# q and k turned by transposing transfers, and block-diagonal k as the stationary operand of the key-side scores

## The diff under test

Two transposing transfers on SyncE's queue (`turned`) write `k4` and `q4` directly from `qk_parts`; the sixteen turns on TensorE and the two copies out of PSUM are gone, and so is `qbd`. The key-side score product takes a 128-column block of `kbd` as its stationary operand and plain `q4` as its moving one, four products of 128 columns in place of one of 512. Each of the seven slots of four values has a new place, so that the two rows of the maxima lie at the same distance in every map, and one transfer writes them all into `q4`. `q4` and `kbd` have five buffers. On SyncE's queue the transfer of the maxima of batch i - 3 comes first in a step, then the two transposing transfers of batch i, a wait for k, and the four copies to `kbd`. On GpSimd the low parts are computed ahead of `x1`.

```diff
-    Q_HI, Q_MID, Q_LO = slice(0, 3), slice(3, 5), 6
-    K_HI, K_MID, K_LO = slice(0, 7, 3), slice(1, 5, 3), 2
-    MAXROW = 5 * HD
+    Q_HI, Q_MID, Q_LO = slice(0, 3), slice(4, 6), 6
+    K_HI, K_MID, K_LO = slice(2, 7, 2), slice(1, 6, 4), 0
+    HI_AT, MID_AT = 2, 5
+    MAX_SLOTS = (3, 7)
+    MAXROW, MAXSTEP = 3 * HD, 4 * HD
+    DEEP = 5
...
-        q4 = ring("q4", 2, [128, SLOTS, T], bf16)
-        k4 = ring("k4", 4, [128, SLOTS, T], bf16)
-        kbd = ring("kbd", 2, [128, MC, SLOTS, T], bf16)
-        qbd = ring("qbd", 4, [128, MC, SLOTS, T], bf16)
+        q4 = ring("q4", DEEP, [128, SLOTS, T], bf16)
+        k4 = ring("k4", 2, [128, SLOTS, T], bf16)
+        kbd = ring("kbd", DEEP, [128, MC, SLOTS, T], bf16)
...
-        turn_ps = bank[1].bitcast(bf16)
...
+            def turned(dst, n, b, s):
+
+                sp.dma_start_transpose(dst, qk_parts[b % 2][:, n, :, :, :].rearrange("t m c d -> t (m c d)")).then_inc(s[b % 2], 16)
+
             for i in range(STEPS):
-                b = i - 1
+                b = i - 3
                 if live(b):
-                    wait(sp, s1["st_ps"], upto(b - 4, SLOTS, SLOTS))
-                    if b < 4:
-                        sp.wait_ge(qbd_clear[b], 1)
-                    sp.wait_ge(s1["q4_ok"], b + 1)
+                    sp.wait_ge(s1["nmT_ok"], b + 1)
+                    sp.dma_start(q4[b % DEEP][MAXROW:128:MAXSTEP, :, :], nmT[:, :]).then_inc(max_in, 16)
+                b = i
+                if live(b):
+
+                    sp.wait_ge(s1["lo_ok"], b + 1)
+                    if b >= 2:
+                        sp.wait_ge(kbd_in[(b - 2) % DEEP], 64 * ((b - 2) // DEEP + 1))
+                    turned(k4[b % 2][:, :, :], 1, b, kT_in)
+                    wait(sp, s1["st_ps"], SLOTS * (b - DEEP + 1))
+                    turned(q4[b % DEEP][:, :, :], 0, b, qT_in)
+
+                    if b < DEEP:
+                        sp.wait_ge(kbd_clear[b], 1)
+                    sp.wait_ge(kT_in[b % 2], 16 * (b // 2 + 1))
                     for g in range(MC):
                         rows = slice(ROWS * g, ROWS * g + ROWS)
-                        sp.dma_start(qbd[b % 4][rows, g, :, :], q4[b % 2][rows, :, :]).then_inc(qbd_in[b % 4], 16)
-
-                    wait(sp, s1["s_ps"], upto(b - 2, SLOTS, SLOTS))
-                    if b < 2:
-                        sp.wait_ge(kbd_clear[b], 1)
-                    sp.wait_ge(s1["k4_ok"], b + 1)
-                    for g in range(MC):
-                        rows = slice(ROWS * g, ROWS * g + ROWS)
-                        sp.dma_start(kbd[b % 2][rows, g, :, :], k4[b % 4][rows, :, :]).then_inc(kbd_in[b % 2], 16)
-                b = i - 3
-                if live(b):
-
-                    sp.wait_ge(s1["nmT_ok"], b + 1)
-                    sp.wait_ge(qbd_in[b % 4], 64 * (b // 4 + 1))
-                    for g in range(MC):
-                        sp.dma_start(qbd[b % 4][ROWS * g + MAXROW:ROWS * g + MAXROW + 2, g, :, :],
-                                     nmT[2 * SLOTS * g:2 * SLOTS * g + 2 * SLOTS, :]).then_inc(max_in, 16)
+                        sp.dma_start(kbd[b % DEEP][rows, g, :, :], k4[b % 2][rows, :, :]).then_inc(kbd_in[b % DEEP], 16)
...
                     pool.wait_ge(s1["ve1_ok"], b + 1)
                     nc.gpsimd.tensor_tensor(rstd1[:, :], ve1[:, :], neg_half[:, 0:1], ALU.pow).then_inc(s1["rstd1_ok"], 1)
+                b = i
+                if live(b):
+
+                    pool.wait_ge(s1["mid_ok"], b + 1)
+                    v = qk_parts[b % 2]
+                    nc.gpsimd.tensor_tensor(v[:, 0, :, Q_LO, :], qk_rest[b % 2][:, 0, :, :], v[:, 0, :, MID_AT, :], ALU.subtract)
+                    nc.gpsimd.tensor_tensor(v[:, 1, :, K_LO, :], qk_rest[b % 2][:, 1, :, :], v[:, 1, :, MID_AT, :],
+                                            ALU.subtract).then_inc(s1["lo_ok"], 1)
...
-                    b = i - 1
-                    if c == 2 and live(b):
-                        act.wait_ge(s1["qT_ps"], b + 1)
-                        wait(act, s1["s_ps"], SLOTS * (b - 1))
-                        if b >= 2:
-                            act.wait_ge(qbd_in[(b - 2) % 4], 64 * ((b - 2) // 4 + 1))
-                        copy(q4[b % 2][:, :, :], turn_ps.rearrange("p (k t) -> p k t", t=T)).then_inc(s1["q4_ok"], 1)
...
+                        if b >= 2:
+                            act.wait_ge(kT_in[b % 2], 16 * (b // 2))
+                            act.wait_ge(qT_in[b % 2], 16 * (b // 2))
...
-                        dve.wait_ge(s1["kT_ps"], b + 1)
-                        wait(dve, s1["st_ps"], SLOTS * (b - 3))
-                        nc.vector.tensor_copy(k4[b % 4][:, :, :], turn_ps.rearrange("p (k t) -> p k t", t=T)).then_inc(s1["k4_ok"], 1)
...
-                            pe.wait_ge(s1["q4_ok"], b + 1)
-                            pe.wait_ge(kbd_in[b % 2], 64 * (b // 2 + 1))
+                            pe.wait_ge(qT_in[b % 2], 16 * (b // 2 + 1))
+                            pe.wait_ge(kbd_in[b % DEEP], 64 * (b // DEEP + 1))
                         wait(pe, s1["s_max"], upto(b, SLOTS, k - 1))
-                        mm(s_bank[k % 2][:, :].rearrange("q (g k) -> q g k", g=MC), q4[b % 2][:, k, :],
-                           kbd[b % 2][:, :, k, :], start=True, stop=True).then_inc(s1["s_ps"], 1)
+                        mm(s_bank[k % 2][:, :].rearrange("q (g k) -> q g k", g=MC), q4[b % DEEP][:, k, :],
+                           kbd[b % DEEP][:, :, k, :], start=True, stop=True).then_inc(s1["s_ps"], 1)
                     b, k = stream(AT_ST, i, c)
                     if live(b):
                         if k == 0:
                             pe.wait_ge(s2["kt_ok"], 1)
                             pe.wait_ge(s2["kint_ok"], 1)
-                            pe.wait_ge(s1["k4_ok"], b + 1)
-                            pe.wait_ge(qbd_in[b % 4], 64 * (b // 4 + 1))
-                            pe.wait_ge(max_in, 64 * (b + 1))
+                            pe.wait_ge(max_in, 16 * (b + 1))
                         wait(pe, s1["exp_ok"], upto(b, SLOTS, k - 1))
-                        mm(st_bank[k % 2][:, :].rearrange("k (g q) -> k g q", g=MC), k4[b % 4][:, k, :],
-                           qbd[b % 4][:, :, k, :], start=True, stop=True).then_inc(s1["st_ps"], 1)
+                        for g in range(MC):
+                            last = mm(st_bank[k % 2][:, T * g:T * g + T], kbd[b % DEEP][:, g, k, :], q4[b % DEEP][:, k, :],
+                                      start=True, stop=True)
+                        last.then_inc(s1["st_ps"], 1)
...
-                    for n, at, signal in ((0, 1, "qT_ps"), (1, 3, "kT_ps")):
-                        if c == at and live(b):
-
-                            if n == 0:
-                                pe.wait_ge(s1["lo_ok"], b + 1)
-                                wait(pe, s1["oa_ok"], 2 * (i - 5))
-                                wait(pe, s1["k4_ok"], b)
-                            else:
-                                pe.wait_ge(s1["q4_ok"], b + 1)
-                            for k in range(SLOTS):
-                                part = qk_parts[b % 2][:, n, MC * k:MC * k + MC, :, :].rearrange("t g c d -> t (g c d)")
-                                last = nc.tensor.transpose(turn_ps[:, T * k:T * k + T], part, ident_h[:, :])
-                            last.then_inc(s1[signal], 1)
```

More of the change, by code:

```diff
@@ L194, in decoder_layer_kernel @@
         half_set, ones_set = sem("half_set"), sem("ones_set")
-        qbd_clear = [sem(f"qbd_clear{n}") for n in range(4)]
-        kbd_clear = [sem(f"kbd_clear{n}") for n in range(2)]
+        kbd_clear = [sem(f"kbd_clear{n}") for n in range(DEEP)]
         lam_step, cleared = sem("lam_step"), sem("cleared")
@@ L200, in decoder_layer_kernel @@
         xT_in, x_in, c_in, cT_in = ([sem(f"{n}{i}") for i in range(2)] for n in ("xT_in", "x_in", "c_in", "cT_in"))
-        kbd_in = [sem(f"kbd_in{n}") for n in range(2)]
-        qbd_in = [sem(f"qbd_in{n}") for n in range(4)]
+        qT_in, kT_in = ([sem(f"{n}{i}") for i in range(2)] for n in ("qT_in", "kT_in"))
+        kbd_in = [sem(f"kbd_in{n}") for n in range(DEEP)]
         max_in = sem("max_in")
-        names = ("qkv_ps hi_ok v_ok rest_ok mid_ok lo_ok qT_ps q4_ok kT_ps k4_ok s_ps s_max mxh_ok mxl_ok nmT_ps nmT_ok "
+        names = ("qkv_ps hi_ok v_ok rest_ok mid_ok lo_ok s_ps s_max mxh_ok mxl_ok nmT_ps nmT_ok "
                  "st_ps exp_ok pv_ps pvs_ok oh_ps rs_ok oa_ok od_ok osq_ok oss_ok ovar_ok orstd_ok on_ok oT_ps oT_ok "
@@ L393, in _ @@
                     sp.wait_ge(s1["nmT_ok"], b + 1)
-                    sp.wait_ge(qbd_in[b % 4], 64 * (b // 4 + 1))
+                    sp.dma_start(q4[b % DEEP][MAXROW:128:MAXSTEP, :, :], nmT[:, :]).then_inc(max_in, 16)
[10 more added lines that the diff above has]
+                    sp.wait_ge(kT_in[b % 2], 16 * (b // 2 + 1))
                     for g in range(MC):
```

(49 more changed lines are left out.)

## The program it belongs to

```python
x = _layernorm(x + _L0_attn_ref(x, ...), axis=-1)       # x: (32, 128, 128)
x = _layernorm(x + _L0_xattn_ref(x, ctx_1024), axis=-1)
x = _layernorm(x + _L0_ffn_ref(x, ...), axis=-1)
...
# _L0_attn_ref: differential attention, 16 heads of 2 maps, head width 4 per map
qkv = x @ w_qkv.T
q, k, v = jnp.split(qkv, 3, axis=-1)
q = q.reshape(B, N, H, 2, HD)
k = k.reshape(B, N, H, 2, HD)
v = v.reshape(B, N, H, 2 * HD)
def sdpa(qi, ki):
    s = jnp.einsum('bnhd,bmhd->bhnm', qi, ki) * scale
    p = jax.nn.softmax(s, axis=-1)
    return jnp.einsum('bhnm,bmhe->bhne', p, v)
a1 = sdpa(q[:, :, :, 0], k[:, :, :, 0])
a2 = sdpa(q[:, :, :, 1], k[:, :, :, 1])
o = a1 - lam * a2
o = _rms_norm(o, sub_norm_w, EPS) * (1.0 - LAMBDA_INIT)
return o.transpose(0, 2, 1, 3).reshape(B, N, C) @ w_proj.T + b_proj
```

## The kernel as it stood

| | us |
|---|---|
| time, median of 3 runs (lowest, highest) | 463.07 (462.81, 463.20) |
| the profiled execution | 463.01 |
| its span on the slowest core (others) | 461.2 (457.2 to 460.1) |
| busy: TensorE | 364.4 (79%) |
| busy: VectorE | 373.3 (81%) |
| busy: ScalarE | 334.1 (72%) |
| busy: GpSimd | 279.0 (60%) |

### One profiled run, no edit

How to read it: one execution, slowest core, us unless ns; L and a number is a source line. 1 busy time by engine, 2 the same in 40 slices (tenths; PEclk the granted TensorE clock), 3 DMA queues, 4 the chain that set the end, 5 groups by cost and what they waited for, 6 DMA issues and landing times.

```text
span 461.2 us, 12773 instructions; the slowest of 8 cores (457.2 to 461.2 us)
## 1 busy us (share of the span) xinstructions
PE 364.4 (79%) x3963; PEld 219.7 (48%) x3963; DVE 373.3 (81%) x1307; ACT 334.1 (72%) x796; POOL 279.0 (60%) x367
## 2 busy tenths in 40 slices
PE   1577899999999999999999999999998860022453
PEld 0333445555556565565655655555467630021452
DVE  5186778888989898999989989898665659995886
ACT  2347889898999898998999989987862542008971
POOL 6313146776888787798887879876985210480221
PEclk9889999999999999999999999999995795555559
DMA  5543455453222253532225242221000100000000
GB/s 116 147 108 99 100 136 118 107 139 86 69 65 65 52 139 93 102 70 62 50 75 134 60 103 51 52 68 27 4 2 1 54 39 1 0 4 3 1 4 25
DMA packets 34494, 30.34 MB, mean 66 GB/s; under 512 B 12028, under 2 KB 25340, under 8 KB 34300
## 3 DMA queue, kind: packets, MB, share of 16 engines
q1 hardware_dynamic: 34284, 29.46, 26.3%
q10 hardware_dynamic: 144, 0.07, 0.0%
HBM read 11.94 MB, written 0.26 MB: 26 GB/s over the span
## 4 chain that ended last, share of the span: by engine, by line
PE 55%; DVE 16%; SPq 9%; issue 8%; ACT 6%; DMA 5%; POOL 1%; DVEq 0%; POOLq 0%; ACTq 0%
PE psum L1100 11%; PE psum L1135 10%; PE psum L1147 10%; PE psum L1183 5%; PE psum L1113 5%; SPq L389 4%; SPq L396 3%; DMA qbd<-nmT 3%; PE psum L1170 3%; DVE topi L914 2%; ACT wsb L528 2%; PE psum L1086 2%; PE psum L1199 1%; DVE top L905 1%; PE psum L1217 1%
## 5 line engine op out<-in xcount | busy, mean ns | idle before, releaser
L773 DVE TENSOR_REDUCE nmax<-psum 128x4 f32<-128x512 f32 x256 | 170.1, 669 | 17.1 <-PE psum L1135 16.9
L577 ACT ACTIVATE p<-psum 128x512 f32<-128x512 f32 x256 | 150.9, 607 | 20.8 <-PE psum L1147 20.3
L1135 PE MATMUL psum<-kbd,q 128*128 128x512 bf16 x256 | 98.6, 387 | 8.8 <-DVE nmax L773 3.6
L1147 PE MATMUL psum<-qbd,k 128*128 128x512 bf16 x256 | 96.4, 379 | 8.0 <-DMA qbd<-nmT 6.7
L433 POOL TENSOR_TENSOR orstd<-ovar,neg_half 128x16 f32<-128x16 f32 x32 | 93.7, 2929 | 3.7 <-DVE ovar L851 3.7
L1100 PE MATMUL psum<-p,vp 128*32 128x256 f32 x1024 | 68.7, 385 | 0.3 <-ACT p L577 0.2
L469 POOL TENSOR_TENSOR qk_parts<-qk_rest,qk_parts 128x128 bf16<-128x128 f32 x32 | 14.6, 456 | 66.7 <-ACT qk_parts L528 66.7
L1135 PEld LDWEIGHTS psum<-kbd,q 128*128 128x128 bf16 x256 | 25.3, 99 | 46.0 <-issue 27.8
L528 ACT ACTIVATE pv_s<-psum 128x512 f32<-128x512 f32 x64 | 38.1, 595 | 11.0 <-PE psum L1100 10.5
L1100 PEld LDWEIGHTS psum<-p,vp 128*32 128x32 f32 x1024 | 26.6, 109 | 37.6 <-ACT p L577 15.9
L1183 PEld LDWEIGHTS psum<-ident_h,qk_parts 128*128 128x128 bf16 x512 | 34.7, 100 | 17.6 <-POOL qk_parts L470 3.7
(11 more groups left out here) (156 smaller groups left out, 761.9 us busy)
## 6 DMA issues: line engine op xcount, KB each, us to landing
qbd<-q SPq DMA_DIRECT2D x128, 64.0 KB, 2.6
kbd<-k SPq DMA_DIRECT2D x128, 64.0 KB, 2.0
xT_all<-in_xT SPq DMA_DIRECT2D x4, 512.0 KB, 5.5
x_all<-in_x SPq DMA_DIRECT2D x4, 512.0 KB, 5.5
qbd<-nmT SPq DMA_DIRECT2D x128, 4.0 KB
cT_all<-in_ctxT SPq DMA_DIRECT2D x4, 480.0 KB, 5.4
c_all<-in_ctx SPq DMA_DIRECT2D x4, 480.0 KB, 5.3
iota_t<-const_iota SPq DMA_DIRECT2D x1, 1024.0 KB, 5.2
```

The source lines that it names most:

```text
L577: nc.scalar.activation(p32[:, k, :], st_bank[k % 2][:, :], ACT.Exp, scale=SCALE).then_inc(s1["exp_ok"], 1)
L773: nc.vector.tensor_reduce(nmax[b % 2][:, MC * k:MC * k + MC], s_bank[k % 2][:, :].rearrange("q (g k) -> q g k", g=MC), AX.X, ALU.max, nega ...
L1135: mm(s_bank[k % 2][:, :].rearrange("q (g k) -> q g k", g=MC), q4[b % 2][:, k, :], kbd[b % 2][:, :, k, :], start=True, stop=True).then_inc( ...
L1147: mm(st_bank[k % 2][:, :].rearrange("k (g q) -> k g q", g=MC), k4[b % 4][:, k, :], qbd[b % 4][:, :, k, :], start=True, stop=True).then_inc ...
```

## Timing with the edit

Change in run time: -3.1%.

| | before | after |
|---|---|---|
| time, median of 4 runs (lowest, highest), us | 462.94 (462.81, 463.20) | 448.19 (447.42, 449.57) |
| span of the slowest core in the profiled execution, us | 461.2 | 445.7 |
| busy: TensorE, us | 364.4 | 341.7 |
| busy: VectorE, us | 373.3 | 354.7 |
| busy: ScalarE, us | 334.1 | 306.7 |

The ratio is 0.9691, with a 95% interval of 0.9671 to 0.9711: 14.75 us less. One execution of a later run (ScalarE's copy put back alone) took 473.99 us, with granted clocks down to 0.81 on one half of the chip, and is left out of that run's median and ratio. The kernel before was timed again beside each later run (463.88 and 464.00 us), and each ratio is to that time.

A forecast was written before the change was run, and what follows sets the result against it. The prediction took TensorE, ScalarE and VectorE together, none alone, to bound the attention steps. From 463 us it took off 16 us and gave back 4 us, for 451 us, with 438 to 495 as the range.

The forecast's parts named there:

- No engine alone is the bound, and all three must get lighter: In the 9.55 us attention steps, TensorE, ScalarE and VectorE share score streams; a step shortens only if all three get lighter.
- The least of three savings, 0.5 us a step: Per attention step, TensorE nets 1.3 - 0.8 = 0.5 us, the least of three engines' savings, giving about 9.05 us.
- 32 times the saving, less 4 us for the longer way to the first scores: Over 32 batches, 0.5 us each saves 16 us; the longer way to the first scores gives back perhaps 4 us.
- The transposing transfers hold the queue for under 3 us each: On SyncE's DMA queue, each must occupy it for under about 3 us for the 9.05 us step to hold.
- The feared 4 us each: On SyncE's queue, about 4 us per transposing transfer sets an 11 us step and 509 us; slower given chance 0.4.

## Looking back

### Why the prediction was right, and which of its terms missed

The time fell from 462.94 to 448.19 us; 451 was forecast, with 438 to 495 as the range. The main cause is that TensorE lost its sixteen 128-column turns per batch and, in the same change, ScalarE lost the copy that would have become the next bound: with the turns alone put back the kernel took 463.77 us, with the two copies alone put back 458.34. The steady attention step went from about 9.5 to 8.77 us.

**No engine alone is the bound, and all three must get lighter.** This held for TensorE and ScalarE, and is what the runs show best; for VectorE it is not shown. Put back alone, the turns made the step 9.63 us and the time 463.77, no different from the kernel before. Equal work for both copies alone, with no turn and no shared bank, made it 9.17 us and 458.35. ScalarE's copy alone, 1.05 us, made it 9.12 us. The two parts, as put back, cost 0.86 and 0.40 us of step, 1.26 together, while the change, which also brought the split product, saved some 0.73 at once: they overlap. By these runs (neither was made on the kernel before), taking only the copies away would have brought next to nothing, and taking only the turns away about a third of the gain: with the copies and their bank back the ratio to the kernel before was 0.9889, where the whole change had 0.9691. VectorE's share was small: its 0.68 us beside ScalarE's added 0.05 us of step, and it was never put back alone. ScalarE's time counts although it is not full because it is late in one slot: the key-side product waited 0.36 us for the exponential in each step. Nor is it shown that TensorE works through all of a step, as the prediction read from its busy row: with ScalarE's copy put back that row was as full, 9.07 of 9.13 us, in spite of this wait.

**The least of three savings, 0.5 us a step.** Here a term was mis-sized. The prediction counted 0.65 us for eight turns, the time of their weight loads, and 0.1 us more for each score product in four pieces. On TensorE's timeline eight turns push the next product back by 0.45 us, 0.90 a batch, and four products of 128 columns take 0.22 us, as one of 512. With the key-side product as one of 512 columns again (in the other orientation, to measure its time) the step was 8.68 us and the time 445.12: the split cost 0.09 us a step and 2 to 6 us in all, against 0.8 us a batch as predicted. The net saving was about 0.8 us on TensorE instead of 0.5. The least of the three would then have been VectorE's 0.68 us, and the step gained more than that, 0.73: the rule of the least saving does not hold as it was put, only the savings of TensorE and ScalarE mattered. The mistake in the sizes was to take the weight loads' busy time for the price, though a load runs beside the matmul before it. The trace shows it: the four loads of this score product begin at 206.31 us, with the product before theirs, and take 0.42 us, while the four products take 0.22 us from 206.52 on.

```profile
206.31 0.42 PEld L1133 LDWEIGHTS psum<-q,kbd 128*128 128x128 bf16 x4 [0.23 <-issue]
```

The Trainium skill, "TensorE: Matmul & The Clock Gate", says in "Step-by-step: what each phase is for" that the weights of the next tile load while the matmul of the present one runs. The trace agrees, by the two starts above.

**32 times the saving, less 4 us for the longer way to the first scores.** The step saved more than was forecast, but in fewer steps than 32, and the errors largely cancelled: that the forecast came within 3 us is luck in this part. The steps are counted by a marker that occurs once a batch, GpSimd's power of -1/2 on the head variances. On the slowest core nothing is gained up to the seventh batch, at 124.20 us against 123.25; 14.5 us are gained over the next 21 steps, and nothing over the last four. The deduction of 4 us had no row behind it; the first marker came 1.6 us later, at 63.74 against 62.13. What kept the fill long was above all the SyncE queue. From 60 to 110 us its copies of k start 3.6 to 4.9 us after the transfer of k began, of which the queue is idle for 0.8 to 1.3 us, the four copies then take it 2.4 us or more, and input loads stand between. With those copies, that wait and TensorE's wait for them left out from the sixth batch on, the seventh marker came 7.7 us earlier on the slowest core and 5 us earlier at the median of the eight cores, the steady step stayed at 8.77 us, and the time was 441.57 us. So some 5 to 8 us stayed in the fill for that reason, and not for a single delay at the start. The engines' work counts in the fill too: with the turns put back alone the seventh marker's median over the cores was 123.7 us, with ScalarE's copy alone 123.4, against 121.1. The fill also differs by 6 us between the cores, and the slowest of them sets the time.

**The transposing transfers hold the queue for under 3 us each.** This held: 1.25 us for k and 1.38 for q at the median, landing in 3.6 us. The feared 4 us each did not come, so neither did 509 us. But the bound of 3 us left out the wait for k and the input loads. With the wait, the queue's turn took 7.2 us of the steady step of 8.77, with 1.5 us to spare; with the loads too, and longer issues, it took 8.3 to 9.9 us from 60 to 99 us, in the fill, where the queue was the bound. The Trainium skill, "DMA: Bandwidth & Descriptors", "Latency and other measured facts", gives transposing transfers an effective rate of 261 GB/s where a middle dimension is not contiguous, and about 350 to 400 GB/s for the contiguous case. For 256 KB that would be 0.7 to 1.0 us, an estimate from that page; the landing of 3.6 us holds issue and completion as well, and no run here separates them.

### What to carry to other kernels

Where engines stand near each other in a pipelined step, what a piece of work costs when it is put back alone is not what its removal alone would save, and such prices don't add up: look for the engine that comes next before you count a saving. On TensorE, measure from the start of an operation to the start of the next one; the busy time of loads counts what is hidden, and the busy time of pipelined matmuls can cover a wait. Count a saving per step only over the steps that are bound by what you lighten, and look separately at the fill, where a queue of transfers with a wait for a landing in it can be the bound. Where the metric is the slowest core, compare all cores: a single core's fill can differ by several us from the next.

### What the runs showed of the hardware

Two stretches of the steady steps, the first of before and the second of after (span, PE, PEld, DVE, ACT, POOL, clock, DMA share, GB/s):

```profile
123.50:314.00 190.50, 188.47 (x1674) 111.08 (x1677) 174.80 (x554) 171.72 (x434) 156.08 (x221) 1.00 0.33 77
```

```profile
124.00:301.00 177.00, 173.81 (x1830) 114.26 (x1828) 162.66 (x534) 154.96 (x413) 155.45 (x222) 1.00 0.61 111
```

The DMA engines' share of busy time nearly doubles, 0.33 to 0.61, for 1.4 times the bytes a second. One difference is the packets; this line is from the page of the profile of after:

```profile
DMA packets 95933, 38.73 MB, mean 87 GB/s; under 512 B 77564, under 2 KB 90876, under 8 KB 95740
```

The whole execution before had 34,494 packets, 12,028 of them under 512 bytes. That is some 65,500 small ones fewer; if the 64 transposing transfers brought them all, it is an estimated 1,024 each. Whether they are why the share grew more than the bytes, no run shows by itself.

A transposing transfer took 3.1 us to land at the least and 6.1 at the most. The longest landings are not confined to the fill: from 125 to 300 us one took 5.8 us. Whether the small packets or the input loads beside them do that was not tried.
